# State update in 32-column tiles, and the state's application as a step of its own, in a fused FFN / retention / FFN kernel

**Profiler page.** One profiled execution on the slowest core, in us unless ns is written; L12 is line 12 of the kernel. 1 busy time (PEld: TensorE's weight loads), 2 busy tenths in 40 slices (PEclk: granted clock), 3 DMA queues, 4 the chain that ended last, 5 costly groups with the idle time before them and its releaser, 6 DMA issues.

```text
span 157.8 us, 3241 instructions
## 1 busy us (share of the span) xinstructions
PE 150.9 (96%) x1115; PEld 118.8 (75%) x1115; DVE 124.4 (79%) x271; ACT 78.0 (49%) x179; POOL 68.3 (43%) x76
## 2 busy tenths in 40 slices
PE   5998999999999999999999999899899999999992
PEld 2375688788979568857886968588688888888991
DVE  0897999997897778659877779979844999656684
ACT  3576996786204050526345272528566557473310
POOL 3455444775963300571745537177599320000000
PEclk9999999999999999999999999999999999999999
DMA  4999304804000000000000000000000000001203
GB/s 146 317 366 312 141 0 86 319 2 133 0 0 4 0 0 4 0 0 0 6 0 6 0 0 4 0 0 6 0 2 4 0 0 0 0 0 36 68 33 133
DMA packets 7008, 8.40 MB, mean 53 GB/s; under 512 B 449, under 2 KB 5713, under 8 KB 6993
## 3 DMA queue, kind: packets, MB, share of 16 engines
q1 hardware_dynamic: 6816, 8.13, 15.8%
q10 hardware_dynamic: 176, 0.07, 0.2%
HBM read 7.15 MB, written 1.05 MB: 52 GB/s over the span
## 4 chain that ended last, share of the span: by engine, by line
PE 85%; DVE 5%; POOL 3%; DMA 2%; issue 2%; ACT 2%; ACTq 0%; POOLq 0%
PE bank L1153 26%; PE bank L1181 13%; PE bank L1209 9%; PE bank L1253 5%; PE bank L1277 5%; PE bank L1333 5%; PE bank L1221 5%; PE bank L1224 5%; PE bank L1290 2%; PE bank L1236 2%; DMA xt<-in_L_attn_x 2%; PE bank L1269 2%; POOL rstd L315 2%; DVE stats L693 1%; PE bank L1107 1%
## 5 line engine op out<-in xcount | busy, mean ns | idle before, releaser
L1153 PE MATMUL bank<-hh,gate_r 128*128 128x512 f32 x92 | 25.7, 402 | 0.0
L1153 PE MATMUL bank<-hh,up_r 128*128 128x512 f32 x92 | 25.5, 400 | 0.1
L1181 PE MATMUL bank<-down_r,fhi 128*128 128x256 f32 x96 | 24.1, 289 | 0.0
L337 POOL TENSOR_TENSOR grstd<-gve,neg_half 128x16 f32<-128x16 f32 x8 | 23.4, 2928 | 0.7
L1181 PE MATMUL bank<-down_r,flo 128*128 128x256 f32 x96 | 23.3, 281 | 0.0
L797 DVE TENSOR_TENSOR sc<-bank,msk 128x512 f32<-128x512 f32 x32 | 20.7, 682 | 1.0 <-PE bank L1253 1.0
L452 ACT ACTIVATE gact<-bank,vec 128x512 f32<-128x512 f32 x24 | 16.3, 684 | 9.1 <-PE bank L1153 8.2
L1153 PEld LDWEIGHTS bank<-hh,up_r 128*128 128x128 f32 x92 | 16.8, 188 | 4.2 <-issue 0.5
L1153 PEld LDWEIGHTS bank<-hh,gate_r 128*128 128x128 f32 x92 | 16.9, 188 | 4.0 <-ACT gate_r L401 0.4
L460 ACT ACTIVATE fhi<-fuse 128x512 fp32r<-128x512 f32 x24 | 14.6, 625 | 10.8 <-DVE fuse L740 10.8
L1181 PEld LDWEIGHTS bank<-down_r,fhi 128*128 128x128 f32 x96 | 18.1, 188 | 1.0 <-issue 0.6
(11 more groups left out here) (90 smaller groups left out, 287.2 us busy)
## 6 DMA issues: line engine op xcount, KB each, us to landing
raw<-in_rotation SPq DMA_DIRECT2D x1, 1536.0 KB, 7.7
out<-xt SPq DMA_DIRECT2D x8, 128.0 KB, 1.7
raw<-in_L_ffn_down_w SPq DMA_DIRECT2D x2, 384.0 KB, 7.3
wqkv<-in_L_attn_w_qkv SPq DMA_DIRECT2D x1, 768.0 KB, 9.3
xt<-in_L_attn_x SPq DMA_DIRECT2D x2, 256.0 KB, 3.3
xt<-in_L_attn_x SPq DMA_DIRECT2D x1, 512.0 KB, 5.6
raw<-in_rotation SPq DMA_DIRECT2D x1, 512.0 KB, 3.5
raw<-in_L_ffn_gate_w SPq DMA_DIRECT2D x1, 384.0 KB, 6.1
```

The source lines that it names most:

```text
L337: pool.tensor_tensor(grstd[:, c % 2], gve[:, :], neg_half[:, :], ALU.pow).then_inc(grstd_done, 1)
L1153: mm = pe.matmul(dst[:, :], wr[m][:, k * I + i * P:k * I + (i + 1) * P], half[:, k, g % NG, :], start=(k == 0 and half is hhi), stop=(k == ...
L1181: mm = pe.matmul(downs[d][:, 0:C], half[:, g % NG, i, t * P:(t + 1) * P], wr["down"][:, i * C:(i + 1) * C], start=(i == 0 and half is fhi) ...
```

**Old kernel.**

| | before |
|---|---|
| time, median of 3 | 159.93 us (159.87 to 160.2) |
| profiled execution, its own time | 159.65 us |
| its span | 157.8 us |
| PE (TensorE matmul) busy | 150.9 us (96%) |
| DVE (VectorE) busy | 124.4 us (79%) |
| ACT (ScalarE) busy | 78.0 us (49%) |
| POOL (GpSimd) busy | 68.3 us (43%) |
| granted TensorE clock | full in all slices |
| chain that ended last | PE 85%, DVE 5%, POOL 3%, DMA 2%, issue 2%, ACT 2% |

**Task.**

```python
x = x + 0.5 * ffn(layernorm(x))          # 256 -> 768 -> 256, gate/up/down, fp8-rounded weights
x = x + attn(layernorm(x))
x = x + 0.5 * ffn(layernorm(x))

def attn(x):
    q, k, v = split(x @ w_qkv)           # 16 heads of 16
    q, k = xpos(q), xpos(k)              # rotation
    scores = einsum('bhtd,bhsd->bhts', q, k) * D ** -0.5 * decay_mask   # causal, gamma_h ** (t - s)
    y = einsum('bhts,bhsd->bhtd', scores, v)
    yn = (y - mean_per_head) / sqrt(var_per_head + EPS) * gn_weight + gn_bias
    return (silu(x @ w_g) * yn) @ w_proj
```

**Modification.**

`update_state` becomes eight matmuls, one for each group of two heads, with 32 weight columns (the group's rotated k) and 32 moving columns (the group's v), where it was two of 128 by 128. Only the diagonal 32-column groups are computed; `mask_kv` spreads the 64 result columns over the 256 of the masked update and masks them. The result moves from the second half of bank 0 to the first columns of bank 2, where the values' projection also lands, with the waits that this needs. The application of the state leaves `values` and becomes `apply_state`; for tile 5 it stands before the transpose of y of tile 4, for tile 7 between the transpose of y of tile 6 and `take_high`. `update_state` moves to just ahead of the values (behind them for tiles 0 and 6), `mask_kv` moves back in VectorE's order, `roots` comes before `add_state` on GpSimd, and some copies of ScalarE change places.

```diff
--- before.py
+++ after.py
@@ -212,7 +212,8 @@
 
         pairs = [[(bank[2], bank[3]), (bank[4], bank[5])], [(bank[1], bank[2]), (bank[3], bank[4])]]
         downs = [bank[6], bank[7]] * TH + [bank[i] for i in (7, 0, 7, 0, 7, 0, 5, 6)]
-        b_y, b_kv, b_qk, b_vg = bank[0][:, 0:C], bank[0][:, C:2 * C], bank[1], bank[2]
+        b_y, b_qk, b_vg = bank[0][:, 0:C], bank[1], bank[2]
+        b_kv = bank[2][:, 0:KC * 2 * D]
         b_sc = bank[3:7]
         b_qkT, b_turn = b_sc[0], b_sc[1]
         b_turned_y = [bank[7]] * (NT - 1) + [bank[5]]
@@ -372,12 +373,12 @@
             add_down(5)
             add_down(6)
             add_down(7)
+            roots(X_ROOTS + 4)
             add_state(1)
-            roots(X_ROOTS + 4)
             for c in range(2, 5):
                 group_roots(c - 2)
+                roots(X_ROOTS + c + 3)
                 add_state(c)
-                roots(X_ROOTS + c + 3)
             group_roots(3)
             add_state(5)
             group_roots(4)
@@ -584,14 +585,14 @@
             copy_h2(1)
             copy_qk(0)
             copy_h2(2)
+            copy_v(1)
             copy_qk(1)
-            copy_v(1)
             copy_y(0)
+            copy_v(2)
+            copy_qk(2)
             copy_h2(3)
-            copy_qk(2)
             take_y(0)
             copy_y(1)
-            copy_v(2)
             for c in range(2, 5):
                 copy_h2(c + 2)
                 copy_v(c + 1)
@@ -606,8 +607,8 @@
             take_y(4)
             copy_y(5)
             copy_qk(7)
+            copy_v(7)
             affine(4)
-            copy_v(7)
             copy_y(6)
             c, j0 = NT - 1, NG * NI
             take_y(c - 2)
@@ -805,8 +806,10 @@
                 if c >= 2:
                     dve.wait_ge(state_done, c - 1)
                 dst = kvm[:, :, :] if c else state[:, 1]
-                dve.tensor_tensor(dst, b_kv.rearrange("p (k d) -> p k d", k=KC),
-                                  own.unsqueeze(1).to_broadcast([P, KC, P]), ALU.mult).then_inc(kvm_done, 1)
+                dve.tensor_tensor(dst.rearrange("p k (r w) -> p k r w", r=HG),
+                                  b_kv.rearrange("p (k w) -> p k w", k=KC).unsqueeze(2).to_broadcast([P, KC, HG, 2 * D]),
+                                  own.rearrange("p (r w) -> p r w", r=HG).unsqueeze(1).to_broadcast([P, KC, HG, 2 * D]),
+                                  ALU.mult).then_inc(kvm_done, 1)
 
             def per_head(t):
                 return t.rearrange("p (h d) -> p h d", h=H)
@@ -943,17 +946,17 @@
             rotate(1)
             mask_scores(0, 2)
             mask_scores(0, 3)
+            rotate_parts(2)
             mask_kv(0)
-            rotate_parts(2)
             rotate(2)
             mask_scores(1, 0)
             mask_scores(1, 1)
             scale_down(7)
             mask_scores(1, 2)
-            mask_kv(1)
             mask_scores(1, 3)
             tile_stats(12)
             mean_var(12)
+            mask_kv(1)
             norm_tile(12)
             for c in range(2, 5):
                 group_var(c - 2)
@@ -964,18 +967,17 @@
                 if c >= 3:
                     add_proj(c - 3)
                 group_norm(c - 2)
-                mask_kv(c)
                 mask_scores(c, 2)
                 mask_scores(c, 3)
                 norm_stats(NT + c + 3, NT + c + 4)
                 gated(c - 2)
+                mask_kv(c)
                 norm_tile(NT + c + 3)
             rotate_parts(6)
             group_var(3)
             mask_scores(5, 0)
             mask_scores(5, 1)
             tile_stats(16)
-            mask_kv(5)
             rotate(6)
             mask_scores(5, 2)
             add_proj(2)
@@ -984,6 +986,7 @@
             tile_stats(17)
             rotate_parts(7)
             mean_var(16)
+            mask_kv(5)
             mean_var(17)
             tile_stats(18)
             gated(3)
@@ -994,13 +997,13 @@
             mask_scores(6, 1)
             mask_scores(6, 2)
             add_proj(3)
-            mask_kv(6)
             group_norm(4)
             mask_scores(6, 3)
             tile_stats(19)
             norm_tile(16)
             mean_var(19)
             norm_tile(17)
+            mask_kv(6)
             gated(4)
             norm_tile(18)
             norm_tile(19)
@@ -1093,6 +1096,7 @@
                 if g == 2:
                     pe.wait_ge(rs_done, NT)
                     pe.wait_ge(sg_done, NT)
+                    pe.wait_ge(kvm_done, NT - 1)
                 if g == 3:
                     pe.wait_ge(gd_done, NT)
                     pe.wait_ge(x2_done, NT - 1)
@@ -1217,6 +1221,8 @@
                     pe.wait_ge(silu_done, NG * NI)
                 else:
                     pe.wait_ge(sg_done, c)
+                if c >= 2:
+                    pe.wait_ge(kvm_done, c - 1)
                 for k in range(KC):
                     pe.matmul(b_vg[:, 0:C], h2[:, c % 2, k, :], wqkv[:, k, 2 * C:3 * C], start=(k == 0), stop=(k == KC - 1))
                 for m in range(KC):
@@ -1254,20 +1260,20 @@
                                        qM[at, k].rearrange("p m t -> p (m t)"), start=True, stop=True)
                 mm.then_inc(sc_done, 1)
 
-            def values(c):
-
-                pe.wait_ge(v_done, c + 1)
-                if c < NT - 1:
-                    pe.wait_ge(kvm_done, c + 1)
-                if c >= 1:
-                    pe.wait_ge(yT_done, c)
-                    pe.wait_ge(qT_copied, c + 1)
+            def apply_state(c):
+
+                pe.wait_ge(yT_done, c)
+                pe.wait_ge(qT_copied, c + 1)
+                pe.wait_ge(kvm_done, 1)
                 if c >= 2:
                     pe.wait_ge(state_done, c - 1)
-                if c >= 1:
-                    for k in range(KC):
-                        pe.matmul(b_y[:, k * P:(k + 1) * P], state[:, c % 2, k, :], qT[:, c % 2, k, :], start=(k == 0), stop=False,
-                                  skip_group_check=True)
+                for k in range(KC):
+                    pe.matmul(b_y[:, k * P:(k + 1) * P], state[:, c % 2, k, :], qT[:, c % 2, k, :], start=(k == 0), stop=False,
+                              skip_group_check=True)
+
+            def values(c):
+
+                pe.wait_ge(v_done, c + 1)
                 for k in range(KC):
                     for r in range(HG):
                         if k == 0:
@@ -1281,14 +1287,13 @@
             def update_state(c):
                 pe.wait_ge(rot_done, 2 * (c + 1))
                 pe.wait_ge(v_done, c + 1)
-                if c == 0:
-                    pe.wait_ge(hlo_done, KC * NG)
-                else:
-                    pe.wait_ge(yT_done, c)
-                    pe.wait_ge(kvm_done, c)
+                pe.wait_ge(sg_done, c + 2)
                 for k in range(KC):
-                    mm = pe.matmul(b_kv[:, k * P:(k + 1) * P], rot[:, c % 2, C + k * P:C + (k + 1) * P],
-                                   v_own[c % 2][:, 4 * k:4 * k + 4], start=True, stop=True)
+                    for r in range(HG):
+                        a = k * HG + r
+                        mm = pe.matmul(b_kv[r * 2 * D:(r + 1) * 2 * D, k * 2 * D:(k + 1) * 2 * D],
+                                       rot[:, c % 2, C + a * 2 * D:C + (a + 1) * 2 * D], v_own[c % 2][:, a],
+                                       start=True, stop=True)
                 mm.then_inc(kv_done, 1)
 
             def turn_y(c):
@@ -1391,17 +1396,18 @@
             turn_h2(2)
 
 
-            update_state(0)
             turn_qk(1)
             project_qk(2)
             values(0)
+            update_state(0)
             scores(1)
+            project_vg(2)
             down(7)
             turn_qk(2)
             turn_h2(3)
+            turn_y(0)
+            apply_state(1)
             update_state(1)
-            turn_y(0)
-            project_vg(2)
             values(1)
             project_qk(3)
             scores(2)
@@ -1410,35 +1416,39 @@
                     project_out(c - 3)
                 project_vg(c + 1)
                 turn_h2(c + 2)
-                update_state(c)
                 turn_qk(c + 1)
                 turn_gn(c - 2)
                 project_qk(c + 2)
                 turn_y(c - 1)
+                apply_state(c)
+                update_state(c)
                 values(c)
                 scores(c + 1)
-            update_state(5)
             project_vg(6)
             turn_h2(7)
             project_out(2)
             project_qk(7)
             turn_gn(3)
             turn_qk(6)
+            apply_state(5)
             turn_y(4)
+            update_state(5)
             values(5)
             scores(6)
-            update_state(6)
             project_out(3)
             turn_qk(7)
             project_vg(7)
             turn_gn(4)
+            apply_state(6)
             values(6)
+            update_state(6)
             turn_y(5)
             scores(7)
 
             c, j0 = NT - 1, NG * NI
             turn_h(2)
```

(21 more changed lines are left out.)

**Estimate beforehand.** TensorE was taken to set the pace where the change acts, between 60 and 115 us. Filled waits 0.9 us plus form 0.15 us gave 1.05 us, less 0.1 to 0.2 us for small waits: 159.0 us, range 158.4 to 159.9.

**Effect.** The kernel needs nearly the same time, 0.28% less.

| | before | after |
|---|---|---|
| time, median of 17 runs each | 159.96 us | 159.52 us (159.16 to 159.92) |
| ratio to before | | 0.9972 (95% interval 0.9965 to 0.9979) |
| profiled execution, its own time | 159.65 us | 159.67 us |
| its span | 157.8 us | 157.3 us |
| PE / DVE / ACT / POOL busy | 150.9 / 124.4 / 78.0 / 68.3 us | 151.1 / 124.5 / 77.8 / 68.4 us |

The change is faster by 0.44 us, where 0.93 us was forecast (from 159.93 us, the time known then, to 159.0 us). In it the change gains 0.84 us.

The account below looks back on a forecast made before the run.

Parts of the forecast that it names:

- two waits of TensorE: Before tile 4's turn of y and before tile 7's subtraction of the high part: filling them saves 0.9 us together.
- the cheaper form of the update: State update as 16 entries of 32 weight columns: about 0.43 instead of 0.45 us, 0.15 us over seven updates.
- new small waits: Allowance of 0.1 to 0.2 us kept back from the 1.05 us gain, at no named place.
- nothing else on the path is added: On the chain of waits, the change adds no further cost, so the gain sums to 1.05 us.
- Tile 5's place: Application of the state inside the 0.51 us wait before tile 4's turn of y: about 0.45 us saved.
- Tile 7's: Application between the last turn of y and the high part's subtraction, during ScalarE's 0.60 us pass: about 0.45 us saved.
- the rate of the values: In the update, 16 entries at the values' some 27 ns each cost about 0.43 us, gaining 0.02 us each time.
- The closest place: Group normalization after the later masking: ends near 89.4 us, TensorE wants it at about 89.8 us, so it fits closely.

Follow-up runs that it names:

- lightened form: The kernel before, with VectorE's masking of the scores covering only the first 64 of 128 tokens in each group; 159.91 us, ratio 1.0003.

**Why the prediction was right in direction and wrong in size.**

The prediction was faster by 0.93 us: 0.9 us from two waits of TensorE that the state's application was to fill, 0.15 us from the cheaper form of the update, less 0.1 to 0.2 us kept back for new small waits. Measured were 0.44 us, a ratio of 0.9972 (0.9965 to 0.9979), and 0.61 us, a ratio of 0.9960 (0.9946 to 0.9973), when both kernels were timed once more on another chip.

**Main cause.** The form and the filled waits together are worth what was forecast; the new orders that came with them, above all the later places of the updates and of their masking, take a good part of it back. With only the form and the two filled waits put into the old orders the kernel took 158.77 us (ratio 0.9936), 1.0 us less than the kernel before. The whole change took 159.52 us. So the further parts of the change, the new orders of all engines and the move of the update's bank, cost 0.58 us by the ratios of the first measurement (0.36% of 159.96 us) and 0.38 us by those of the second. In the traces 0.33 us of it shows in the stage of the retention layer, which here means the time from TensorE's first scores to its last transposes of h: that stage gained 1.17 us with the two parts alone and 0.84 us with the whole change. With one of the new places undone, the update of tile 5 moved from behind the transpose of y to ahead of three sets of transposes, the changed kernel took 158.77 us as well. The step that failed is the last one of the sum, that nothing else on the path is added, for which 0.1 to 0.2 us were allowed.

**Luck in the sum.** That the form and the filled waits came to 1.17 us of the stage, near the 1.05 us forecast, is luck: the waits gave 0.66 us instead of 0.9 us, the form 0.53 us instead of 0.15 us.

**The two filled waits: too high, one of them nearly empty.** Both were counted at 0.45 us. Alone, on the kernel before, they shortened the stage by 0.66 us and the time to 159.17 us. Tile 5's place gave 0.51 us, since the wait of 0.51 us before the turn of y took in the whole application. Tile 7's gave 0.15 us: the work was done inside ScalarE's pass, but the values behind it met their next wait, for VectorE's masked scores, and took 1.56 us instead of 1.05 us in the changed kernel. With half of each masking left out they took 1.05 us there. With this application put back in its old place the changed kernel took 159.33 us, no more than with it. The prediction checked that the operands of the work that it moved were there, and not what the work behind it would wait for once it came earlier.

**The form: right sign, mis-sized.** Forecast were 0.43 us for 16 entries, by the rate of the values (27 ns each), so 0.02 us gained at each update. The 16 entries delay the values behind them by 0.15 us, 9 ns each. The values move 128 columns and the update 32, which the rate left out; that this is the reason was not tested. The 0.2 us that it took off the values for entering their form is in none of its rows; in the kernel before, the step between forms shows on the way out, where a projection behind the values took 1.91 us instead of 1.72 us. The gain hangs on the neighbours. Between transposes it is 0.04 us, because the next full-width instruction takes 0.15 us more (0.59 us instead of 0.44 us); behind the scores it is 0.19 us; beside the values about 0.3 us. All seven are worth 0.53 us of the stage in the old places (time 159.36 us), and 2.19 us of it in the new ones: with the old form in the changed kernel it took 161.28 us. The Trainium skill (TensorEngine Tiling (Array Packing), Key Properties) says that a change of tiling mode, other than a change of tile within it, drains the engine. The 0.15 and 0.19 us of these traces agree with it.

**The new places: the missed term.** They gave the form its good neighbours, and paid for it. The update used to stand before the turn of q and k and covered the end of VectorE's rotation. Without it TensorE reaches that turn 0.45 us sooner: the turn for tile 1 then took 0.66 us instead of 0.44 us, for VectorE's rotation ended only at 56.41 us and the turn began at 56.47 us. The closest place, the group norm in the steady rounds (from the scores of tile 3 to those of tile 5), was judged rightly: it was to fit closely, and fits by 0.15 us. The largest loss was in a stretch for which no sum was made, between the scores of tiles 6 and 7: 7.37 us instead of 6.86 us. There VectorE waited 0.35 us for the late update of tile 5 and masked it (0.42 us), its gated product took 0.77 us instead of 0.41 us, and only then came the variance of the group norm, on which GpSimd's inverse root of 2.96 us waits. TensorE was 1.09 us ahead of the kernel before at the scores of tile 6, and this root only 0.05 us, so TensorE stood waiting for the masked scores (0.27 us) and for the group norm (0.16 us). The group norm is the one that counts: with half of each masking left out the first wait was gone, the second was 0.42 us, and the stretch still took 7.38 us. With the update of tile 5 moved ahead the root started 0.25 us earlier and the stretch took 6.86 us again; the one before it took 0.27 us more, and the stage was shorter by 0.25 us.

**How much of it is VectorE's load.** With half of each masking of scores left out in both kernels, the one before stayed at 159.91 us, and the changed one fell to 158.73 us; the stage of the changed one became 0.42 us shorter, that of the one before did not. So the changed kernel leans on VectorE, and the one before did not. But the 0.42 us came in other stretches (tiles 1 to 3 and tile 7), not in the one that lost most: there it is the order of the work that counts, not its amount. Nor does VectorE take back TensorE's freed time however it is freed: the form and the filled waits added up in the old orders (0.53 and 0.66 us alone, 1.17 us together, in the stage).

**What stays open.** In the stage the change gains 0.84 us, close to the forecast; in the time 0.44 us. One part of the difference is outside the span of the instructions: 2.21 us against 1.82 us of the kernel before, and 2.04 against 1.81 us in the second measurement. The new orders are not enough to bring this about: with them and the old form of the update it was 1.84 to 1.88 us in five runs. The kernels with the new form had medians of 1.85 to 2.21 us, those with the old form 1.79 to 1.86 us; why the form should matter there was not found. Another part is ahead of the stage, which began 0.30 us later in the profiled execution, in a part that the change does not touch; its cause was not found either. For the same reason the 0.75 us between the changed kernel and the one with tile 5's update ahead is explained by the trace for 0.25 us only, and 0.36 us of it is time outside the span.

**What to carry to other kernels.**

Work moved into a wait is worth the wait only if the instructions behind it are ready that much sooner: follow them to their own next releaser before counting the gain. When work is moved away from the place ahead of an instruction, ask what it was covering there; a place that shows no wait may be one whose neighbour hid it. And make the sum for every stretch that the change reorders, with the steady round as only one of them: here the last two tiles held the filled waits and the largest loss.

Where an engine meets two waits in a row, removing the first may only lengthen the second: look for the one that ends last before naming a cause.

Try the parts of a bundled change on the old orders as well. Here the smaller edit, two parts of the bundle alone, was faster than the whole by 0.58 us against the first measurement and 0.38 us against the second.

**What the runs showed of the hardware that I had not expected.**

- Sixteen fp32 entries with 32 weight columns and 32 moving columns, spread over four groups of columns, cost TensorE 0.15 us beside matmuls of the same form, 9 ns each. The step back to full width costs 0.15 us where a transpose follows the update (0.59 instead of 0.44 us), and 0.19 us where a projection follows the update or the scores (1.06 instead of 0.87 us).
- VectorE's gated product of two SBUF operands took 0.77 us (in one trace 0.78 us) instead of 0.41 us when it began during GpSimd's addition of the state (0.73 us), in the changed kernel and in each of its variants. The Trainium skill (SBUF — State Buffer, Who interferes with whom) says that such a VectorE operation contends with a GpSimd operation that reads SBUF. The traces agree for the addition of the state. They show nothing of it during GpSimd's inverse root: in the kernel before, the two sums of the rotation at 97.07 and 97.40 us, of two SBUF operands each, took their usual 0.41 and 0.42 us within a root of 2.91 us.
- The time outside the span was 1.76 to 1.88 us in the runs of the kernel before whose spans were taken, and 1.91 to 2.52 us in those of the changed kernel. The first load of x released VectorE at 3.96 us in the kernel before and at 3.99 us in its lightened form, and at 4.14 to 4.57 us in the nine others, one profiled execution each.
